# Second attention batch-major, first-half keys ahead of all queries; feed-forward ending in one-tile units

### What is the reference?

```python
q = fm((x @ wq + bq).reshape(B, N, H, Dh))
k = fm((x @ wk + bk).reshape(B, N, H, Dh))
v = (x @ wv + bv).reshape(B, N, H, Dh)
kv = einsum('bnhd,bnhe->bhde', k, v)
z = 1.0 / (einsum('bnhd,bhd->bnh', q, k.sum(axis=1)) + 1e-06)
out = einsum('bnhd,bhde,bnh->bnhe', q, kv, z).reshape(B, N, D) @ wo + bo
...
x = x + ga * out
h = layernorm(x) * (1 + cb) + sb
gate = fp4_linear(h, w_gate); y = fp4_linear(h, w_up)
x = x + gb * fp4_linear(silu(gate) * y, w_down)
```

### Which lines change?

R1 is filled in the order (sequence, token), so that keys of one token half and one sequence are contiguous; the queries QT are kept in that order too. Units of keys are now two sequences of one token half. The order is: eight key units of the first token half, queries 0 to 5, eight key units of the second half with the key products and masks between them, queries 6 and 7. ScalarE computes the relu as well as the exponential. GpSimd adds the projection's bias to the residual once the first numerator product is done, not once the tiles are centred. The feed-forward has 15 units of two tiles and two of one; in each round the down product and its evacuation come ahead of the hidden transposes and theirs; the last tile's store is shared by two queues. A silu of one column is put ahead of the first gate.

```diff
+        UNITS = [(2 * m, 2) for m in range(PAIRS - 1)] + [(NT - 2, 1), (NT - 1, 1)]
+        U = len(UNITS)
...
+        FEATURES = [("k", u) for u in range(8)] + [("q", c) for c in range(6)] + [("k", u) for u in range(8, 16)] + [("q", 6), ("q", 7)]
+
+        def feature(kind, n):
+
+            return FEATURES.index((kind, n))
...
-            for c in range(NT // 4):
+            for c in range(NT // 4 - 1):
                 sp.wait_ge(f_out, 2 * c + 2)
                 for l in range(IL):
                     sp.dma_start(out_tok[l][:, 4 * c:4 * c + 4, :],
                                  R2[B * l:B * (l + 1), 4 * c:4 * c + 4, :]).then_inc(stored, 16)
-            sp.wait_ge(stored, 16 * IL * (NT // 4))
+            sp.wait_ge(f_out, PAIRS)
+            for l in range(IL):
+                sp.dma_start(out_tok[l][:, NT - 4:NT - 1, :], R2[B * l:B * (l + 1), NT - 4:NT - 1, :]).then_inc(stored, 16)
+            sp.wait_ge(f_out, U)
+            for l in range(IL // 2):
+                sp.dma_start(out_tok[l][:, NT - 1:, :], R2[B * l:B * (l + 1), NT - 1:, :]).then_inc(stored, 16)
+            sp.wait_ge(stored, 16 * IL * (NT // 4) + 16 * IL // 2)
...
-            gp.wait_ge(centred, 24)
             gp.wait_ge(ld_l1, 128)
+            gp.wait_ge(l_nd, 1)
             residual_bias(BO1, MOD[1][:, 2, :], R2, 3)
...
-                A(R1[:, 512 * c:512 * c + 512], banks[6 + c % 2], ACT.Copy).then_inc(t_evac, 1)
+                A(BY_BATCH[:, :, 32 * c:32 * c + 32], banks[6 + c % 2].rearrange("p (i b) -> p b i", b=B), ACT.Copy)\
+                    .then_inc(t_evac, 1)
...
-            def query_exponential(c):
-
+            def query_parts(c):
+
+                n = feature("q", c)
                 act.wait_ge(l_q, c + 1)
-                if c >= 2:
-                    act.wait_ge(l_qd, c - 1)
-                A(EX[c % 2][:, :], banks[c % 2][:, :], ACT.Exp, bias=BQ1).then_inc(l_ex, 1)
-
-            query_exponential(0)
-            query_exponential(1)
+                if n >= 2:
+                    act.wait_ge(l_feat, n - 1)
+                A(EX[n % 2][:, :], banks[c % 2], ACT.Exp, bias=BQ1)
+                A(RL[n % 2][:, :], banks[c % 2], ACT.Relu, bias=BQ1).then_inc(l_ex, 1)
+
+            def key_parts(u):
+
+                n, k = feature("k", u), KN[:, 2 * (u % 8):2 * (u % 8) + 2, u // 8, :]
+                act.wait_ge(l_kvd, 2 * u + 1)
+                if n >= 2:
+                    act.wait_ge(l_feat, n - 1)
+                A(EX[n % 2][:, 0:256].rearrange("p (t d) -> p t d", t=2), k, ACT.Exp)
+                A(RL[n % 2][:, 0:256].rearrange("p (t d) -> p t d", t=2), k, ACT.Relu).then_inc(l_ex, 1)
+
+            for u in range(4):
+                key_parts(u)
             centre_tiles(4, HN2, range(24, 32))
-            query_exponential(2)
-            query_exponential(3)
+            for u in range(4, 8):
+                key_parts(u)
+            for c in range(2):
+                query_parts(c)
             linear_input(6)
             linear_input(7)
-            for c in range(4, 8):
-                query_exponential(c)
-            for c in range(16):
-                act.wait_ge(l_kvd, 2 * c + 1)
-                act.wait_ge(l_qd, 8)
-                if c >= 2:
-                    act.wait_ge(l_kk, c - 1)
-                A(EX[c % 2][:, 0:256].rearrange("p (j d) -> p j d", j=2), KN[:, c, :, :], ACT.Exp).then_inc(l_ex, 1)
+            for c in range(2, 6):
+                query_parts(c)
+            for u in range(8, 16):
+                key_parts(u)
+            for c in range(6, 8):
+                query_parts(c)
             for c in range(8):
                 act.wait_ge(l_tr, c + 1)
                 A(R1_bi[:, 2 * c:2 * c + 2, :], banks[6 + c % 2].rearrange("p (b i) -> p b i", b=2), ACT.Copy).then_inc(l_ev, 1)
...
+            A(ZR[:, 0:1], LN[:, 5, 0:1], ACT.Silu)
             silu_gate(0)
             stationary(2)
-            for m in range(PAIRS + 2):
-                if m + 1 < PAIRS:
+            for m in range(U + 2):
+                if m + 1 < U:
                     silu_gate(m + 1)
-                if 1 <= m <= PAIRS:
-                    evacuate_hidden(m - 1)
                 if m >= 2:
                     evacuate_output(m - 2)
-                if m + 3 < PAIRS:
+                if 1 <= m <= U:
+                    evacuate_hidden(m - 1)
+                if m + 3 < U:
                     stationary(m + 3)
+            act.wait_ge(f_out, U)
+            for l in range(IL // 2, IL):
+                act.dma_start(out_tok[l][:, NT - 1:, :], R2[B * l:B * (l + 1), NT - 1:, :]).then_inc(stored_last, 16)
+            act.wait_ge(stored_last, 16 * IL // 2)
...
-            for c in range(8):
-                if c == 4:
-                    linear_transposes(6)
-                    linear_transposes(7)
+            q_bi = QT[:, :].rearrange("p (b i) -> p b i", b=B)
+
+            def queries(c):
+
                 pe.wait_ge(t_evac, 16 + c + 1)
                 if c >= 2:
-                    pe.wait_ge(l_qd, c - 1)
-                mm(banks[c % 2], L1W[:, 0, :], R1[:, 512 * c:512 * c + 512], start=True, stop=True).then_inc(l_q, 1)
-            for b in range(B):
-                if b >= 2:
-                    pe.wait_ge(l_kvd, 2 * (b - 1))
-                for jt in range(2):
-                    last = mm(banks[2 + b % 2][:, 256 * jt:256 * jt + 256], R1_bi[:, b, 128 * jt:128 * jt + 128],
+                    pe.wait_ge(l_ex, feature("q", c - 2) + 1)
+                mm(banks[c % 2], L1W[:, 0, :], BY_BATCH[:, :, 32 * c:32 * c + 32], start=True, stop=True).then_inc(l_q, 1)
+
+            def keys_values(u):
+
+                jt = u // 8
+                pe.wait_ge(t_evac, 16 + 4 * jt + 4)
+                if u >= 2:
+                    pe.wait_ge(l_kvd, 2 * (u - 2) + 2)
+                for t in range(2):
+                    last = mm(banks[2 + u % 2][:, 256 * t:256 * t + 256], BY_BATCH[:, 2 * (u % 8) + t, 128 * jt:128 * jt + 128],
                               L1W[:, 1:3, :], start=True, stop=True)
                 last.then_inc(l_kv, 1)
-            for b in range(B):
-                pe.wait_ge(l_kk, b + 1)
+
+            def key_products(b):
+
+                pe.wait_ge(l_feat, feature("k", 8 + b // 2) + 1)
                 if b >= 2:
                     pe.wait_ge(l_kkd, 2 * (b - 1))
                 if b == 0:
@@ -1215,7 +1258,24 @@
                     last = mm(banks[4 + b % 2][:, 0:129], KN[:, b, jt, :], VN[:, b, jt, 0:129],
                               start=(jt == 0), stop=(jt == 1))
                 last.then_inc(l_kkm, 1)
-            q_bi = QT[:, :].rearrange("p (i b) -> p b i", b=B)
+
+            for u in range(8):
+                keys_values(u)
+            queries(0)
+            queries(1)
+            linear_transposes(6)
+            linear_transposes(7)
+            for c in range(2, 6):
+                queries(c)
+            keys_values(8)
+            keys_values(9)
+            for i in range(8):
+                if i < 6:
+                    keys_values(10 + i)
+                key_products(2 * i)
+                key_products(2 * i + 1)
+            queries(6)
+            queries(7)
...
-            pe.wait_ge(l_qd, 8)
+            pe.wait_ge(l_feat, len(FEATURES))
...
-            for m in range(PAIRS + 2):
-                if m + 1 < PAIRS:
+            for m in range(U + 2):
+                if m + 1 < U:
                     gate_and_up(m + 1)
-                if 1 <= m <= PAIRS:
-                    hidden_transposes(m - 1)
                 if m >= 2:
                     down(m - 2)
-                if m + 3 < PAIRS:
+                if 1 <= m <= U:
+                    hidden_transposes(m - 1)
+                if m + 3 < U:
                     input_transposes(m + 3)
...
-                ve.wait_ge(l_ex, c + 1)
-                step(TS(RL[c % 2][:, :], banks[c % 2], BQ1, 0.0, ALU.add, ALU.max))
-                feature_map(QT[:, 512 * c:512 * c + 512], EX[c % 2][:, :], RL[c % 2][:, :], l_qd)
-
-            query_features(0)
-            query_features(1)
-            for _ in next_statistics[3]:
-                pass
-            query_features(2)
-            query_features(3)
-            for _ in next_norm[3]:
-                pass
-            for c in range(4, 8):
-                query_features(c)
-
-            def keys_values(b):
-                ve.wait_ge(l_kv, b + 1)
-                kv = banks[2 + b % 2].rearrange("p (j s d) -> p j s d", j=2, s=2)
-                for s, dst in enumerate((KN[:, b, :, :], VN[:, b, :, 0:128])):
+                n = feature("q", c)
+                ve.wait_ge(l_ex, n + 1)
+                e, r = (t[n % 2][:, :].rearrange("p (b i) -> p b i", b=B) for t in (EX, RL))
+                feature_map(QT[:, :].rearrange("p (b i) -> p b i", b=B)[:, :, 32 * c:32 * c + 32], e, r, l_feat)
+
+            def keys_values(u):
+                ve.wait_ge(l_kv, u + 1)
```

(103 more changed lines are left out.)

### What does the profiler show before the change?

One profiled execution on the slowest core, in us unless ns is written; L12 is line 12 of the kernel. 1 busy time (PEld: TensorE's weight loads), 2 busy tenths in 40 slices (PEclk: granted clock), 3 DMA queues, 4 the chain that ended last, 5 costly groups with the idle time before them and its releaser, 6 DMA issues.

```text
span 1100.7 us, 21808 instructions
## 1 busy us (share of the span) xinstructions
PE 865.7 (79%) x8587; PEld 658.9 (60%) x8587; DVE 737.1 (67%) x1589; ACT 449.2 (41%) x743; POOL 398.3 (36%) x443
## 2 busy tenths in 40 slices
PE   2473679999999999985379998999996588056775
PEld 1233468888888888864336565666653378035564
DVE  6682435554556555614867888788885786989994
ACT  4850123333333333334554556566564213332331
POOL 6553001433343333333622335343342402413544
PEclk9996789999999999987679999999998799578996
DMA  5065112332332332362000000000000000000011
GB/s 137 0 178 188 43 39 47 74 64 68 92 72 65 66 92 68 66 160 70 0 1 1 1 1 2 1 1 1 1 1 1 0 1 1 0 0 1 20 27 33
DMA packets 69616, 46.45 MB, mean 42 GB/s; under 512 B 35057, under 2 KB 60857, under 8 KB 68793
## 3 DMA queue, kind: packets, MB, share of 16 engines
q1 hardware_dynamic: 52776, 24.75, 9.8%
q0 software_dynamic: 8032, 19.11, 6.7%
q10 hardware_dynamic: 8704, 1.19, 0.7%
HBM read 30.05 MB, written 12.06 MB: 38 GB/s over the span
## 4 chain that ended last, share of the span: by engine, by line
PE 41%; DVE 27%; DMA 8%; SPq 6%; issue 6%; POOL 5%; ACT 5%; ACTq 0%; POOLq 0%; DVEq 0%
PE PS L1022 7%; PE PS L1137 5%; PE PS L1139 5%; PE PS L1138 5%; PE PS L1042 4%; PE PS L1002 3%; PE PS L1026 3%; PE PS L1003 3%; SPq L339 2%; DMA REG<-inverse_sums 2%; DVE HB L1727 2%; DVE XX L1387 2%; DVE REG L1522 2%; DVE XX L1393 2%; DVE AM L1378 2%
## 5 line engine op out<-in xcount | busy, mean ns | idle before, releaser
L1503 DVE TENSOR_REDUCE MX<-PS 128x2 f32<-128x512 f32 x256 | 171.4, 686 | 173.0 <-PE PS L1003 171.3
L759 ACT ACTIVATE REG<-PS 128x1024 f32<-128x1024 f32 x128 | 131.5, 1028 | 243.5 <-PE PS L1026 240.8
L1022 PE MATMUL PS<-XX,TB 96*128 96x64 f16 x2048 | 160.5, 247 | 8.6 <-DMA XX<-NEG 4.5
L1002 PE MATMUL PS<-TM,YY 128*128 128x256 f16 x512 | 129.1, 284 | 34.2 <-DMA YY<-REG 17.1
L1022 PEld LDWEIGHTS PS<-XX,TB 96*128 96x128 f16 x2048 | 133.8, 120 | 24.2 <-issue 12.8
L597 POOL TENSOR_TENSOR HH<-HB,HH 128x512 f16<-128x512 f32 x64 | 75.6, 1181 | 174.2 <-ACT HH L815 174.2
L1003 PE MATMUL PS<-KM,YY 128*128 128x256 f16 x512 | 126.1, 278 | 0.0
L845 ACT ACTIVATE SG<-PS 128x512 f32<-128x512 f32 x128 | 76.2, 595 | 112.3 <-PE PS L1139 112.1
L1727 DVE SCALAR_TENSOR_TENSOR HB<-PS,SG 128x512 f32<-128x512 f32 x128 | 87.7, 685 | 46.1 <-ACT SG L845 46.1
L1026 PE MATMUL PS<-XX,KC 97*128 97x128 f16 x1024 | 108.0, 229 | 0.0
L1137 PE MATMUL PS<-XH,XX 128*128 128x512 f16 x256 | 99.4, 388 | 9.9 <-DVE HB L1727 9.7
(11 more groups left out here) (234 smaller groups left out, 1681.9 us busy)
## 6 DMA issues: line engine op xcount, KB each, us to landing
REG<-inverse_sums POOLq DMA_DIRECT2D x60, 128.0 KB, 3.0
YY<-queries_content ACTq DMA_DIRECT2D x224, 4.0 KB
KC<-keys_strips SPq DMA_DIRECT2D x16, 192.0 KB
keys_strips<-REG POOLq DMA_DIRECT2D x12, 224.0 KB, 7.7
R<-in_L_attn_x SPq DMA_DIRECT2D x32, 64.0 KB, 2.8
out<-R SPq DMA_DIRECT2D x64, 32.0 KB, 1.7
queries_position<-REG POOLq DMA_DIRECT2D x2, 960.0 KB, 15.5
queries_content<-REG POOLq DMA_DIRECT2D x2, 960.0 KB, 18.4
```

Of the source, the lines that this page charges most:

```text
L759: A(P[jt][:, 1024 * up:1024 * up + 1024].rearrange("p (k x) -> p k x", k=2), ST[u % 2], ACT.Exp).then_inc(exp_done, 1)
L1002: mm(o, yp[:, a], TM[p][:, 31 - a:31 - a + T], start=True, stop=False)
L1022: mm(o_pos[:, a], TB[p][0:96, y0:y0 + 128], xp[0:96, 8 * bank + a], start=(a == 0), stop=False, skip_group_check=True)
L1503: nc.vector.tensor_reduce(MX[h % 2][:, 2 * kk:2 * kk + 2], banks[4 + kk % 2].rearrange("p (a j) -> p a j", a=2), AX_X, ALU.max)\
```

### What were the times without the change?

| | |
|---|---|
| median of 3 runs (lowest to highest) | 1099.78 us (1099.21 to 1100.02) |
| the profiled execution: its time, its span | 1102.54 us, 1100.7 us |
| mean granted TensorE clock | 0.91 of full speed |
| VectorE busy over the span | 737.1 us (67%) |
| TensorE matmul busy over the span | 865.7 us (79%) |
| ScalarE, GpSimd busy over the span | 449.2 us, 398.3 us |

### What was expected?

It took VectorE's list and the last quarter's waits to bound the stretch before the numerators, VectorE the feed-forward, then a serial tail: 1099.8 - 10 - 6 + 0.8 = 1084.6 us, range 1077 to 1092.

### Did it help?

The edit saved 1.6% of the run time.

The changed kernel took 1081.84 us (median of 4 runs, 1080.80 to 1084.68), the kernel before 1099.49 us on the same chips: a ratio of 0.9844, 95% interval 0.9824 to 0.9863, or 17.7 us less. Its profiled execution took 1084.68 us with a span of 1082.9 us and a mean granted clock of 0.898 (before: 1102.54, 1100.7, 0.91).

The account below looks back on a forecast made before the run.

Parts of the forecast that it names:

- 10 us from the attention: Last expert to first numerator product: 14.5 us of work removed or cheapened, 4.5 lost, product at about 896 instead of 905.97.
- The bias addition no longer stands beside the scale and the shift: 4 us less.: Ahead of the first numerator product: scale and shift, 3.35 and 3.32 us, fall to some 2.5 together.
- The strongest way to a loss in the forecast: Attention stage: ScalarE becomes the limit, TensorE stays at lower clock, bias addition collides with VectorE; about 1103 us, slower 0.02.
- The relus leave VectorE: 6.0 and 4.5 us: Before the first numerator product: relus move to ScalarE, taking 6.0 us of queries and 4.5 of keys off VectorE.
- 4.5 of the 14.5 us taken away are lost: Before the first numerator product: centring behind key units, two ScalarE passes per query and late last queries lose 4.5 us.
- The key units fill part of the wait; the centring behind four of them and the last two queries lose something.: Before the numerators: key units fill part of VectorE's 12.7 us wait; centring (3.18 us) and last two queries come later.
- The later stages keep their pace.: Stages behind the first numerator product: claimed to run at the same pace as before, no gain or loss.
- The tail gives 6 us.: From the end of the last feed-forward rounding to the end of the span: about 9.5 us instead of 15.6.
- Seven to eight more fixed costs on VectorE, 0.8 us.: Feed-forward: seven to eight more fixed instruction costs on VectorE give about 0.8 us back.

### Why was the prediction nearly right in the sum and wrong in its terms?

I forecast 1084.6 us (1077 to 1092): 10 us from the attention, 6 from the tail, 0.8 given back. Measured were 1081.84 us, from 19.6, 2.5 and 4.4. The errors of the terms, 9.6, 3.5 and 3.6 us, partly cancelled, and that the sum came within 3 us is luck. Of the 19.6 us, 16.2 lie ahead of the first numerator product, where the forecast had its 10.

**The main cause.** The kernel is faster because the stretch from the last expert to the feed-forward is 19.6 us shorter, measured from the last expert addition to the first hidden product (128.5 to 108.9 us); with that part alone the kernel took 1080.38 us. The 16.2 us ahead of the first numerator product are nearly all accounted for by single edits, each read there. The largest part is the bias addition that GpSimd no longer makes beside VectorE: put back into the changed kernel it cost 6.7 us (and the whole kernel took 1087.83 us, 6.0 more); done alone in the kernel before it brought 3.5 (1096.23 us, 3.7 less). Then come the relus on ScalarE, 4.8 us (put back: 1083.44 us); the last quarter's statistics ahead of VectorE's first queries, 3.7 us, tried only in the kernel before (with both: 1091.86 us, 8.1 less); and the interleaved key products, 1.0 us. The order that gives the change its name costs 0.4 us there, and the new layout 0.5. Together 6.7 + 4.8 + 3.7 + 1.0 - 0.4 - 0.5 = 15.3 of the 16.2 us; with the 3.5 us that the bias addition brought in the old order it would be 12.1, so the parts depend on each other. The other 3.5 us lie in the numerator stage and are the layout's (put back: 1084.75 us, the stage 4.1 us longer).

With all queries ahead of all keys again the kernel took 1079.38 us, 2.5 us less than the changed one. That is not the price of the order: 0.4 us of it stands at the first numerator product, 1.8 us arise in the numerator stage and the projection, which that edit leaves alone, at a granted clock of 1.00 where the changed kernel had 0.62 at the start of the one and 0.82 in the other, and 0.9 us in the rounds of the feed-forward, where one wait is missing. The kernel with the relus back on VectorE and the one with the key products behind the keys also ran the numerator stage at a clock of 1.00; both keep the changed order. What lowered the clock in the changed kernel was not isolated.

**"The bias addition no longer stands beside the scale and the shift: 4 us less."** Right in mechanism, too small. GpSimd's additions of SBUF operands slow VectorE's operations with two SBUF operands, and leave those with one operand in PSUM alone: 0.42 us became 1.52 and 1.11, while the additions reading PSUM stayed at 0.41. With the earlier keys in place more such operations stand beside it, and with the additions put back the scale itself started 2.8 us later; so the move is worth more in the changed kernel (6.7 us at the first numerator product) than in the one before (3.5). The Trainium skill, SBUF — State Buffer, section "Who interferes with whom", describes a port pair that the two engines lock, has an instruction with two SBUF inputs contend with GpSimd's reads, and exempts one with at most one outside VectorE's two-port modes; the trace agrees on both, 0.42 against 1.1 to 1.5 us for the one, 0.41 us unchanged for the other. The strongest way to a loss in the forecast had this addition come earlier and collide; the diff puts it later, behind the first numerator product.

**"The relus leave VectorE: 6.0 and 4.5 us", and 4.5 of the 14.5 us taken away are lost.** The relus alone gave 4.8 us at the first numerator product, about the keys' share of 4.5; the queries' relus only changed engine, since ScalarE was the one waited for. What the sum lacked was the statistics: the new list of VectorE puts them 2.9 us earlier (843.28 instead of 846.19 us), on the path experts, statistics, root, centring, scale and shift, last transposes. Moving them was worth 3.7 us in the kernel before with the bias moved. In the changed kernel this lead is spent again on the four key units ahead of the centring: its scale starts 15.2 us after the last expert addition, 14.9 before the change, and 11.3 in the changed kernel with all queries first. I had read the diff for operations taken away and not for operations moved forward.

**"The key units fill part of the wait; the centring behind four of them and the last two queries lose something."** Here the loss ate up the filling: with all queries first the scale came 3.9 us sooner and the first numerator product 0.4 us sooner, though VectorE then stood idle for 5.58 and 4.20 us. An engine's idle time in front of a chain is not worth filling if the filler delays the chain by as much.

**"The later stages keep their pace."** Wrong by 3.5 us. In the numerator stage TensorE loaded queries with a stride of 16 elements (64 bytes) as the stationary operand. The trace of before has 312 ns for such a weight load (median), that of the changed kernel 190; four products took 1.76 us and then 0.98. With the old layout put back the weight load took 312 ns and the pace was 1.76 us again, the stage was 4.1 us longer and the projection began 3.6 us later. The changed kernel got less than the layout can give, since its first sixteen instructions took 3.45 us at a granted clock of 0.62: with the key products moved behind the keys the same stage took 16.1 us at a clock of 1.00, against 20.4 before the change at 1.00 and 16.9 in the changed kernel. The mean of one matmul instruction in the groups by line (383 ns) hid the cost, because instructions overlap; the pace from one round to the next (2.20 us) would have shown that TensorE set it, as VectorE's three operations of a round take 1.5 us. The Trainium skill, SBUF — State Buffer, section "Door 1: The DMA port swizzle", says in a note that SBUF is read in lines of 16 bytes and that every access that goes to a new line pays; that would have named the cost, and the trace agrees, with 312 against 190 ns.

**"The tail gives 6 us."** It gave 2.5. The work behind the last rounding fell from 10.3 to 6.2 us, but the store rose from 5.3 to 6.8. The timeline of the changed kernel's end, with SyncE's and ScalarE's queues:

```profile
1064.30 11.50 SPq L476 DMA_DIRECT2D out<-R  x16
...
1074.15 0.45 POOL L674 TENSOR_TENSOR R<-R,YB 128x128 f32<-128x128 f32 x1
...
1075.61 0.45 POOL L674 TENSOR_TENSOR R<-R,YB 128x128 f32<-128x128 f32 x1
1075.84 3.70 SPq L480 DMA_DIRECT2D out<-R  x8
1076.09 1.78 ACTq L960 DMA_DIRECT2D out<-R  x4
1079.59 1.81 SPq L483 DMA_DIRECT2D out<-R  x4
```

The last result stood at 1076.06 us, and ScalarE's queue had issued its four stores by 1077.9. SyncE needs 0.46 us for each store (3.70 for 8). It issued a batch of eight from 1072.2 to 1075.8 us (the end of the sixteen in the first line), another from 1075.84, and came to its own last four only at 1079.59. So a shorter end of the computation met SyncE's queue. That is read from the trace; no run shared the stores out otherwise.

**"Seven to eight more fixed costs on VectorE, 0.8 us."** No row gave this price, about 0.1 us for each of eight instructions, and it was too low: the rounds lost 4.4. Two one-tile units took 8.8 us (from 1061.08 to the last rounding at 1069.83) where one of two tiles had taken 6.2 (1078.92 to 1085.11), 2.6 us more, or 0.3 us for each of eight instructions: an operation of half the size took 0.53 us instead of 0.89, not half. The rest is a new wait, seen in the timeline of the changed kernel at the start of the rounds:

```profile
991.48 3.82 PE L1329 MATMUL PS<-YY,XT 128*128 128x352 f32 x8 [2.38 <-DVE HQ L1915]
...
995.09 2.00 PE L1351 MATMUL PS<-YY,HT 128*128 128x128 f32 x12
...
996.93 0.82 PE L1340 MATMUL PS<-CON,HQ 128*128 128x128 f32 x6
...
997.86 0.89 DVE L1915 TENSOR_TENSOR HQ<-SGP,PS 128x704 f32<-128x704 f32 x1 [1.20 <-PE PS L1340]
```

The hidden product waits for the transposes two units back, and these now stand behind the down product. When gate and up took 3.82 us (2.60 in the next round), at a granted clock of 0.66 against 1.00 from 1001 to 1005 us, the transposes came late by 1.20 us; the same happened at 1018.64 with 1.22 us, behind 4.10 us at a clock of 0.62. Each wait costs 0.9 us: three kernels with the same feed-forward (relus back on VectorE; all queries first; key products behind the keys) have only one of them, and their rounds took 116.8 to 116.9 us instead of 117.8. With the feed-forward as before, the rounds took 113.4 us and VectorE waited in none of them. I had set this reordering down as free.

### What carries over to other kernels?

Before a GpSimd operation is put beside VectorE, look which of VectorE's operations there read two operands from SBUF and whether they stand on the path; moving the GpSimd work into a stage in which VectorE reads PSUM cost nothing here (the stage took 20.4 us with and without it) and was the best single line. Read a diff for what starts earlier, not only for what is gone: statistics moved ahead of two queries were worth 3.7 us. Undo the parts of a composite change one by one: here one of them, the reordering that looked like the idea of the whole, gained nothing (0.4 us lost at the first numerator product), and the feed-forward half brought nothing. Compare the granted clock of each stage before a difference in it is put down to an edit: of the 2.2 us that seemed the price of that order, 1.8 went with the clock.

### What did the runs show of the hardware?

A weight load of 128x128 in float32 took 312 ns from a source with a stride of 64 bytes and 190 ns from a contiguous one, and the pace of the products followed, 1.76 to 0.98 us for four at a granted clock of 1.00; with the old layout put back both values returned. ScalarE's copy from PSUM took the same time with a read stride of 64 bytes as contiguous (median 589 ns in both kernels, 128x512), while its copy that writes SBUF with that stride takes 1.03 us for the same size.

VectorE's scale of 128x512 with both operands in SBUF took 680 to 687 ns alone and 1745 to 1750 ns beside GpSimd's additions, in both kernels that had it there (the one before, and the changed one with the bias addition put back).
